# A recommendation tower on one core: units are transposed and scaled three steps ahead, and their pairwise products are formed one step late

## What was changed

The loop starts at step -3 instead of -2. Step `i` still expands unit `i` and contracts unit `i + 1`, but transposes, the quadratic form and the row scaling are those of unit `i + 3`, and the pairwise products, the merge and the shuffle are those of unit `i - 1`. The dense rows of the first linear layer go through two PSUM banks in turn instead of four, so that the expansion's bank is not used for them, and the wait for their copies moves from the expansion of unit 0 to its pairwise products. The pieces of the tile's linear layers are placed elsewhere in the steps. On SyncE the loads of `wb` and of `mw` go out one after another, each after the one before has landed.

```diff
@@ -233,7 +233,7 @@
         def d_bank(o):
-            return (pg[:, :], ph[:, :], pv[:, 0, :], pv[:, 1, :])[o]
+            return (pg[:, :], ph[:, :])[o % 2]
         def z_out():
@@ -268,16 +268,21 @@
             sp.dma_start(w1s[:, KD:KW, :], w1[:, KD:KW, :]).then_inc(ld_wr, 16)
+            sp.wait_ge(ld_wr, 16)
             for q in range(4):
+                if q:
+                    sp.wait_ge(placed, 16 * q)
                 n, lo = (NK, NK) if q < 3 else (NK - 1, NK + 1)
                 at = PR * ((q + 1) % 4)
                 sp.dma_start(wb[PR * q:PR * q + PR, 0:n, :], wlt[at:at + PR, lo:lo + n, :]).then_inc(placed, 16)
             sp.dma_start(wb[3 * PR:P, NK - 1, :], wlt[3 * PR:P, NG - 1, :]).then_inc(placed, 16)
+            sp.wait_ge(placed, 16 * 5)
             for q in range(4):
+                if q:
+                    sp.wait_ge(merged, 16 * q)
                 lo = 0 if q < 3 else 1
                 at = PR * ((q + 1) % 4)
                 sp.dma_start(mw[PR * q:PR * q + PR, 0:NK, :], wlt[at:at + PR, lo:lo + NK, :]).then_inc(merged, 16)
-            sp.wait_ge(placed, 16 * 5)
             for r in range(NM - 1):
                 at = PR * ((r + 1) % 4) + NM
                 sp.dma_start(wb[r:P:PR, 0:NK, :], wlt[at:at + NM, (r + 1) // 4, :].rearrange("(g q) d -> q g d", q=4)
@@ -369,7 +374,6 @@
                 if u == 0:
                     pe.wait_ge(setup_v, V["ws9r"])
-                    pe.wait_ge(dense_ready, KH)
                 else:
                     pe.wait_ge(t_ready, 2 * u)
                 for s in range(2):
@@ -392,7 +396,10 @@
                     pe.wait_ge(setup_a, AS["xt"])
                     pe.wait_ge(setup_a, AS["ones"])
                 if u:
-                    pe.wait_ge(zq_ready, u)
+                    pe.wait_ge(z_ready, u)
+                    pe.wait_ge(zx_ready, u)
+                else:
+                    pe.wait_ge(dense_ready, KH)
                 for s in range(2):
                     for j in range(UR):
                         b = t * TILE + s * HALF + UR * m + j
@@ -510,6 +517,8 @@
             def dense_rows(o):
                 if o == 0:
                     pe.wait_ge(ld_wr, 16)
+                if o >= 2:
+                    pe.wait_ge(dense_ready, o - 1)
                 for c in range(KR):
                     mm = pe.matmul(d_bank(o), w1s[:, KD + c, o * P:(o + 1) * P], dts[:, c, :],
                                    start=(c == 0), stop=(c == KR - 1))
@@ -544,61 +553,59 @@
             x_product()
             last_scale()
             x_transposes()
-            for i in range(-2, NU + 1):
+            for i in range(-3, NU + 1):
                 t, k = i // UPT - 1, i % UPT
                 if 0 <= i < NU:
                     expand_bias(i)
                     expand(i)
+                if 0 <= i - 1 < NU:
+                    gram(i - 1)
                 if 0 <= i + 1 < NU:
                     contract(i + 1)
-                if 0 <= t and k == 0:
-                    flat_linear(t, 0)
                 if 0 <= t and k == 1:
-                    flat_linear(t, 3)
-                    flat_linear(t, 4)
+                    flat_linear(t, 2)
                 if 0 < t and k == 2:
                     top2(t - 1, 2)
                     top2(t - 1, 3)
                 if 0 <= t and k == 3:
                     top1(t, 0)
-                    top1(t, 1)
                 if i in (2, 3):
                     zx_weights(2 * i - 4)
-                if 0 <= i + 2 < NU:
-                    transposes(i + 2)
-                if 0 <= t and k == 0:
-                    flat_linear(t, 1)
-                if 0 < t and k == 1:
-                    top2(t - 1, 0)
+                if 0 <= i - 1 < NU:
+                    shuffle(i - 1)
+                if 0 <= i + 3 < NU:
+                    transposes(i + 3)
+                if 0 <= t and k == 1:
+                    flat_linear(t, 3)
                 if 0 <= t and k == 2:
                     z_transposes(t)
                 if 0 <= t and k == 3:
-                    top1(t, 2)
-                if i == -1:
-                    x_sums()
-                if 0 <= i + 2 < NU:
-                    quadratic(i + 2)
-                if 0 <= i < NU:
-                    gram(i)
+                    top1(t, 1)
+                if 0 <= i + 3 < NU:
+                    quadratic(i + 3)
                 if i in (-2, -1):
                     dense_rows(2 * i + 4)
                     dense_rows(2 * i + 5)
                 if 0 <= t and k == 0:
-                    flat_linear(t, 2)
-                if 0 < t and k == 1:
+                    flat_linear(t, 0)
+                    flat_linear(t, 1)
+                if 0 < t and k == 0:
+                    top2(t - 1, 0)
                     top2(t - 1, 1)
+                if 0 <= t and k == 1:
+                    flat_linear(t, 4)
                 if 0 < t and k == 2:
                     top3(t - 1)
                 if 0 <= t and k == 3:
+                    top1(t, 2)
                     top1(t, 3)
+                if i == 1:
+                    x_sums()
                 if i in (2, 3):
                     zx_weights(2 * i - 3)
-                if 0 <= i < NU:
-                    shuffle(i)
+            flat_linear(NT - 1, 2)
             flat_linear(NT - 1, 3)
             flat_linear(NT - 1, 4)
-            top2(NT - 2, 0)
-            top2(NT - 2, 1)
             top2(NT - 2, 2)
             top2(NT - 2, 3)
             top1_dense()
@@ -759,38 +766,38 @@
             x_norm()
             ones()
             x_affine()
-            for i in range(-2, NU + 1):
+            for i in range(-3, NU + 1):
                 t, k = i // UPT - 1, i % UPT
+                if i == 2:
+                    x_sums_copy()
                 if 0 <= i < NU:
                     squares(i, 0)
                     squares(i, 1)
                 if 0 <= t and k == 2:
                     std_o(t)
+                if 0 <= i - 1 < NU:
+                    zq_base(i - 1)
+                if 0 <= i < NU:
+                    std_y(i)
                 if 0 <= i + 1 < NU:
                     wt_copy(i + 1)
-                if 0 <= i < NU:
-                    std_y(i)
-                if i == 0:
-                    x_sums_copy()
-                if 0 <= i + 2 < NU:
-                    embt_copy(i + 2)
+                if 0 <= i + 3 < NU:
+                    embt_copy(i + 3)
+                if 0 <= i - 1 < NU:
+                    z_copy(i - 1)
+                    zx_copy(i - 1)
+                if 0 < t and k == 0:
+                    relu1_tile(t - 1)
+                if 0 < t and k == 2:
+                    relu2(t - 1)
+                if 0 <= i + 3 < NU:
+                    std_rows(i + 3)
                 if i == -2:
                     dense_copy(0)
                     dense_copy(1)
                 if i == -1:
                     dense_copy(2)
                     dense_copy(3)
-                if 0 < t and k == 0:
-                    relu1_tile(t - 1)
-                if 0 < t and k == 2:
-                    relu2(t - 1)
-                if 0 <= i < NU:
-                    zq_base(i)
-                if 0 <= i + 2 < NU:
-                    std_rows(i + 2)
-                if 0 <= i < NU:
-                    z_copy(i)
-                    zx_copy(i)
                 if i == 2:
                     scale_merged(0)
                     scale_merged(1)
@@ -798,6 +805,7 @@
                     scale_merged(3)
                 if i == 3:
                     scale_x_rows()
+                if i == 4:
                     zx_weights_copy()
             relu2(NT - 2)
             std_o(NT - 1)
@@ -1049,29 +1057,27 @@
             spread_wsi()
             split_bias()
             bias_products()
-            for i in range(-2, NU + 1):
+            for i in range(-3, NU + 1):
                 t, k = i // UPT - 1, i % UPT
                 if 0 < t and k == 3:
                     y_copy(t - 1)
                 if 0 <= i < NU:
                     var_y(i, 0)
                     var_y(i, 1)
+                if 0 <= i - 1 < NU:
+                    zq_merge(i - 1)
                 if 0 <= t and k == 2:
                     normalise(t)
                 if 0 <= i < NU:
                     scale_y(i, 0)
                     scale_y(i, 1)
-                if 0 <= i + 2 < NU:
-                    products(i + 2)
-                if 0 <= i < NU:
-                    zq_merge(i)
-                if 0 <= i + 2 < NU:
-                    scale_rows(i + 2)
+                if 0 <= i + 3 < NU:
+                    products(i + 3)
+                    scale_rows(i + 3)
                 if i == -2:
                     spread_wsi_rest()
-                if i == -1:
+                if i == 0:
                     merge_mask()
-                if i == 0:
                     z_weights()
                 if i == 1:
                     merged_scales()
```

## The program it belongs to

```python
e = jnp.stack([tbl_f[ids[:, f]] for f in range(26)], axis=1)       # 512 x 26 x 64
x = layer_norm(dense_t @ Wd.T, gd, bd)                              # 512 x 128
y = layer_norm(jnp.einsum('bnd,ed->bne', e, Ws), gs, bs)            # 512 x 26 x 128
y = layer_norm(jnp.einsum('bne,pn->bep', y, Wsi), gsi, bsi)         # 512 x 128 x 32
T = jnp.concatenate([x[:, None, :], jnp.swapaxes(y, 1, 2)], axis=1) # 512 x 33 x 128
Z = jnp.einsum('bnd,bmd->bnm', T, T)
out = layer_norm(Z[:, TRIL_I, TRIL_J] @ Wl.T, gl, bl) * mask        # 528 -> 512, first 384 kept
h = jnp.concatenate([out, dense_t], axis=1)
h = jnp.maximum(h @ W_top1 + b_top1, 0.0)
h = jnp.maximum(h @ W_top2 + b_top2, 0.0)
return h @ W_top3
```

## Baseline

| what | value |
|---|---|
| median of three runs | 197.18 us (195.53 to 197.42) |
| the profiled execution | 196.67 us, span 194.9 us |
| TensorE matmuls busy | 152.3 us (78%) |
| TensorE weight loads busy | 103.6 us (53%) |
| VectorE busy | 114.9 us (59%) |
| GpSimd busy | 103.1 us (53%) |
| ScalarE busy | 72.1 us (37%) |
| chain that ended last | TensorE 52%, VectorE 18%, ScalarE 9%, DMA 6%, GpSimd 4% |

### Profiler output for the unedited kernel

One profiled execution on the slowest core, in us unless ns is written; L12 is line 12 of the kernel. 1 busy time (PEld: TensorE's weight loads), 2 busy tenths in 40 slices (PEclk: granted clock), 3 DMA queues, 4 the chain that ended last, 5 costly groups with the idle time before them and its releaser, 6 DMA issues.

```text
span 194.9 us, 5295 instructions
## 1 busy us (share of the span) xinstructions
PE 152.3 (78%) x2211; PEld 103.6 (53%) x2211; DVE 114.9 (59%) x268; ACT 72.1 (37%) x185; POOL 103.1 (53%) x112
## 2 busy tenths in 40 slices
PE   0362396985849897989778999998999996959794
PEld 0261253334435564545466866665875665644593
DVE  0838124338789818675688765779868567460500
ACT  2007102244334282725245263364445534311111
POOL 5777777877777777777777777787000000000000
PEclk9999999999699999999999999999999999799969
DMA  5999553434346111111111111111000000000000
GB/s 164 379 210 219 103 123 94 111 110 123 95 130 185 34 29 30 27 27 24 30 30 28 27 28 27 30 32 27 10 3 0 3 3 0 3 2 3 0 0 0
DMA packets 6965, 12.21 MB, mean 63 GB/s; under 512 B 2445, under 2 KB 2701, under 8 KB 6718
## 3 DMA queue, kind: packets, MB, share of 16 engines
q1 hardware_dynamic: 3614, 8.47, 15.7%
q0 software_dynamic: 3328, 3.41, 9.0%
HBM read 11.87 MB, written 0.00 MB: 61 GB/s over the span
## 4 chain that ended last, share of the span: by engine, by line
PE 52%; DVE 18%; ACT 9%; issue 9%; DMA 6%; POOL 4%; SPq 0%; ACTq 0%; POOLq 0%; DVEq 0%
PE pg L400 7%; PE pv L385 6%; PE po L429 5%; PE pq L343 5%; DVE vary L837 5%; DMA emb<-table,idx 4%; PE pw L363 4%; PE pg L415 4%; DVE tt L847 4%; POOL emb L318 3%; PE ph L460 3%; ACT sq L642 3%; PE pv L377 2%; PE po L536 2%; PE ph L472 2%
## 5 line engine op out<-in xcount | busy, mean ns | idle before, releaser
L318 POOL DMA_INDIRECT emb<-table,idx x104 | 100.5, 966 | 31.8 <-issue 31.4
L837 DVE TENSOR_REDUCE vary<-sq 128x16 f32<-128x512 f32 x32 | 20.5, 681 | 19.0 <-ACT sq L642 18.9
L363 PEld LDWEIGHTS pw<-sel,emb 128*128 128x128 f32 x128 | 18.9, 190 | 14.8 <-issue 8.3
L363 PE MATMUL pw<-sel,emb 128*128 128x192 f32 (+4 forms) x128 | 21.9, 314 | 1.9 <-DVE emb L829 1.9
L642 ACT ACTIVATE sq<-pv 128x512 f32<-128x512 f32 x32 | 17.3, 593 | 12.9 <-PE pv L385 12.8
L343 PE MATMUL pq<-g,embt 128*128 128x128 f32 x104 | 16.4, 300 | 7.1 <-ACT embt L625 6.9
L847 DVE TENSOR_TENSOR tt<-pv,invy 128x512 f32<-128x512 f32 x32 | 20.6, 686 | 0.6
L343 PEld LDWEIGHTS pq<-g,embt 128*128 128x128 f32 x104 | 13.7, 202 | 13.2 <-ACT embt L625 11.0
L385 PE MATMUL pv<-wt,wvf 64*128 64x512 f32 x64 | 17.7, 633 | 0.0
L817 DVE TENSOR_TENSOR prod<-pq,emb 128x384 f32<-128x384 f32 (+1 forms) x16 | 9.4, 589 | 13.7 <-PE pq L343 10.5
L654 ACT ACTIVATE zq<-pg 128x144 f32<-128x144 f32 x16 | 4.6, 290 | 34.4 <-PE pg L400 34.4
(11 more groups left out here) (138 smaller groups left out, 211.3 us busy)
## 6 DMA issues: line engine op xcount, KB each, us to landing
wl<-wlt SPq DMA_DIRECT2D x8, 256.0 KB, 2.8
emb<-table,idx POOLq DMA_INDIRECT x104, 2.6
mw<-wlt SPq DMA_DIRECT2D x4, 256.0 KB
wb<-wlt SPq DMA_DIRECT2D x3, 256.0 KB, 8.6
w1s<-w SPq DMA_DIRECT2D x3, 256.0 KB, 2.7
b_sb<-pack_b SPq DMA_DIRECT2D x1, 648.5 KB, 5.0
dts<-denset SPq DMA_DIRECT2D x1, 512.0 KB, 5.4
w1s<-w SPq DMA_DIRECT2D x1, 512.0 KB, 7.5
```

Of the source, the lines that this page charges most:

```text
L318: pool.indirect_dma_start(emb[:, k, :], None, table, bass.IndirectOffsetOnAxis(ap=idx[:, k:k + 1], axis=0)).then_inc(gathered[u], 16)
L363: mm = pe.matmul(pw[(t * UPT + mm_) % 2][:, (lo - UR * mm_) * PR:(hi - UR * mm_) * PR], lhs, sel[:, c, lo - b0:hi - b0, :].rearrange("p j ...
L837: dve.tensor_reduce(vary[u % 2][:, s * UR:(s + 1) * UR], sq[:, s, :].rearrange("p (b q) -> p b q", q=PR), AX.X, ALU.add).then_inc(vary_rea ...
```

## Forecast, written ahead of the run

The prediction took TensorE to bound the steady part, losing time to waits of its own order. Some 8 us off the waits, 2 off the start and 2 back gave -8 us, to 189 us, range 184 to 195.

## On the chip

Change in run time: +3.3%.

The changed kernel took 202.87 us (median of 4 runs, 202.42 to 204.28), the kernel before 196.59 us beside it (4 runs, 195.53 to 197.42). The ratio is 1.0334, with a 95% interval of 1.0256 to 1.0413: slower, against a forecast of 189 us. The profiled execution after took 202.42 us with a span of 200.6 us, 5.7 us more than the 194.9 us of before.

The account below looks back on a forecast made before the run.

Parts of the forecast that it names:

- the serial loads should let the first gathers land sooner ... 2 us off: At the start: first gathers land sooner and the expansion no longer waits for the dense rows, 2 us off.
- the strongest way to the slower result: Steps 2 and 3: late linear-layer weights stall TensorE, just-in-time gathers hold each later step, 200 us; chance of slower 0.07.
- I take off some 8 of those 9.3 us: TensorE's waits before the shuffle (5.2 us) and pairwise products (4.1 us): postponing both one step saves some 8 us.
- the tail for which the prediction had added time: After the last steps: one more step of latency, counted with the new order's short waits as 2 us back.
- The new order exposes short waits of its own: 2 us back.: In the reordered steps: new short waits, which together with the tail's extra step of latency give 2 us back.
- The floor of about 185 us: Gathers until about 137 us; span not much below 139 + 39.6 after unit 15's transposes + 6 for a step.

## Review

### Why the prediction was wrong

**The main cause.** The change made the kernel slower because two things it moved, neither of them the order of the units, held TensorE in its in-order stream at the start. Chaining the loads of `wb` and `mw` moved the landing of the linear layer's weights `wl` from 52.4 to 67.2 us. TensorE forms the zx weights, a product of `wl`, in steps 2 and 3, and stood 5.8 us for the landing in step 2. ScalarE copies that product to where the linear layer (`flat_linear`) takes it; moving the copy from step 3 to step 4 held the first matmuls of that layer 2.85 us. After each stand the next four matmuls ran at a granted clock of 0.50 and cost 1.9 us more. With the loads put back alone the kernel took 197.3 us, with the copy put back alone 198.1 us, with both 192.4 us, against 202.9 us for the change and 196.2 to 196.6 us for the kernel before. The serial loads alone, put into the kernel before, took it to 204.8 us.

**"At the start, the serial loads should let the first gathers land sooner ... 2 us off."** The relief was there, and the 2 us were about right: the first transposes start at 17.5 us instead of 22.1, and of this 2.5 us are left when unit 0 is expanded. But the sum booked only this side of the serial loads. The other side stood in the prediction as the strongest way to the slower result, weights delivered late and TensorE standing at the zx weights, with 200 us, and got a chance of 0.07. That was the step that failed. What would have priced it was at hand: a load of 256 KB landed in 2.8 us by its median in the page before, `wl` was already a chain of eight, and TensorE took the first of its blocks at 61.0 us, only 8.6 us after the last had landed. Waiting for some eight more loads in front of that chain, at 2.8 us each, is some 22 us by an estimate from these rows, far more than the 8.6 us of slack; the first `wl` load went out at 43.0 us instead of 25.1. The Trainium skill (DMA: Bandwidth & Descriptors, section "Anatomy of one DMA — SWDGE (gpsimd) path") has a fit of about 2.0 us fixed plus bytes over 436 GB/s, made for loads that GpSimd issues; for 256 KB that is an estimate of 2.6 us. The `wl` chain here, issued by SyncE, ran at 2.7 to 3.0 us a load after its first, so this trace agrees with it nearly. That most of a link is fixed cost is also what the new chain points to: there the loads of 256 KB took 3.3 us by their median, and one of 64 KB still took 2.8.

**The late copy was not in the sum at all.** The diff showed the copy of the zx weights moving from step 3 to step 4, and the first `flat_linear` of step 4 waits for it. On ScalarE it came behind step 4's own root for the row scaling, which needs the quadratic form that stands just ahead of `flat_linear` on TensorE. So TensorE had to finish one piece, and VectorE and ScalarE to answer, before its next. It stood 2.85 us, until 95.2 us into the run; with the copy back in step 3 the wait was gone and the four matmuls took 1.88 us instead of 3.75. The profile names the releaser of that wait only as "issue".

**"I take off some 8 of those 9.3 us"** for the shuffle and the pairwise products. This failed too. The totals over the whole run were taken as savings of the steady steps. Eight steps, from the expansion of unit 5 to that of unit 13, took 63.2 us before, 63.1 us after, and 63.1 to 63.2 us in the variants with the new order and both moved parts put back. Of the 5.2 us before the shuffle only 3.2 lay in these steps, and 2.4 are still there after; the wait for the transposed copy before the quadratic form grew in them from 0.6 to 1.6 us. Of the 4.1 us before the pairwise products none lay there: 2.9 us lay in the last two steps. Over the whole run the shuffle's wait grew from 5.2 to 9.3 us, by the 4.2 us before the first one. What the order does save lies at the end: 12.2 us instead of 16.1 from unit 13 to unit 15, and 26.0 us instead of 27.5 from there on, the tail for which the prediction had added time. Part of that is the wait before the pairwise products, which is gone; part is only work done earlier, the transposes of the last unit and two pieces of `top2` (24 of its matmuls stand in the eight steps after, 16 before). With the early parts put back the order was worth 3.7 us (192.4 against 196.2).

**"The new order exposes short waits of its own: 2 us back."** One was longer than that. Small setup operations on VectorE (3.3 us: the mask of the merge, which stood a step earlier in the kernel before, and the factors of the zx weights) stand between the row scaling of step 0 and the first variance of step 1. The merge of unit 0, which was ahead of those factors in step 0, now comes behind all of them in step 1, and the first shuffle waited 4.2 us for it. By the traces this cost the change nothing, because TensorE would only have stood longer for the weights that landed at 67.2 us; in the change alone it was not tried. With loads and copy put back it did cost: moving the setup to step -2 brought 192.4 down to 188.2 us. Whether the old order would gain from that move as well was not tried.

**The floor of about 185 us,** set by the gathers' end and by the work after them, was nearly met, but not for the reason given. The variant with loads and copy put back and the setup moved early came to 188.2 us, and its fastest run had a span of 184.8 us. There the last gather is issued at 134.8 us, yet unit 15 is transposed only at 143.9 us, so the gathers' end was not what held it; and from those transposes to the end of the span it took 43.1 us, 3.4 us more than before and not 6. That this variant comes near the forecast 189 us is in part luck: it has a move of the setup that neither kernel has, and it gains at the start and at the end, not in the steps where the forecast looked.

### What to carry to other kernels

When a change chains loads that went out together, follow the queue to its last user: find when each later load lands and which in-order engine takes it first, and compare the delay with that slack before booking the relief for the first loads. A wait's total in a profile is not a saving unless the engine behind it also has idle time in the same steps; look in which steps the wait lies, and measure the step's period by one repeated operation in both traces. When a producer moves to a later step, look for consumers that kept their place.

### What the runs showed of the hardware that was not expected

A stand of a few microseconds costs TensorE more than the stand. After 5.8 us without matmuls, and after one of only 2.85 us (granted clock 0.54 within it), the next four matmul records of 128x512 ran at a granted clock of 0.50 and took 3.75 us together, against 1.88 us at full clock, so that the 2.85 us became 4.7. A long stand was not needed: in the variant with the setup moved early the granted clock fell to 0.50 at 81.3 us after stands of 1.3 and 0.6 us. The Trainium skill (TensorE: Matmul & The Clock Gate, Part 1, "What's actually happening") says that the clock of the array is gated by how busy it has been recently, between 1.2 and 2.4 GHz; the granted clocks of 0.50 and 1.00 here agree.

Serialising loads did relieve the gathers: with the loads chained, the first unit's rows were there for TensorE at 18.1 us at the latest, in the new order as in the old one; with the loads all issued at once, the transposes waited for them until about 22 us in each kernel. A chain that keeps this and still brings the `wl` weights early was not tried.
